# Taps of the last strip's second tile: three fp32r passes over high and low parts in place of plain fp32 products

### What does this kernel compute?

```python
def _L0_conv_ref(x, fft_filter, w_in, w_dw, w_out):       # x: (2, 384, 256, 256) fp32
    t = jnp.einsum('bchw,oc->bohw', x, w_in)
    tp = t.reshape(b, hid, hb, P, wb, P)                   # 8 x 8 patches
    tf = jnp.fft.rfft2(tp, axes=(3, 5)) * fft_filter[None, :, None, :, None, :]
    t = jnp.fft.irfft2(tf, s=(P, P), axes=(3, 5)).reshape(b, hid, h, w)
    t = jax.lax.conv_general_dilated(t, w_dw, ..., padding='SAME', feature_group_count=hid)   # 3 x 3, per channel
    x1, x2 = t[:, :hid // 2], t[:, hid // 2:]
    g = jax.nn.gelu(x1, approximate=False) * x2
    return jnp.einsum('bchw,oc->bohw', g, w_out)

x = x + _L0_conv_ref(_gn(x), ...)                          # group norm over 32 groups, eps 1e-5
```

### What does the change do?

The taps and the second tile of `t_buf` for the last two strips are split in high and low parts of type fp32r, and each product of a diagonal and a shifted window becomes three: high by high, low by high, high by low. ScalarE makes 18 diagonals where it made 9, and copies the high part of the tile (18 rows of 130 for the last full strip, 4 rows for the one after it); VectorE subtracts it to get the low part. The new tiles lie over buffers that are free by then (`xt`, `bx_hi` and `bx_lo`, `tf`), which adds waits: ScalarE's copy waits for the last mixing product (`a_done`), VectorE's subtraction for the last inverse transform (`d_done`). The split of the taps themselves is done on VectorE during the statistics.

```diff
@@ -320,11 +320,17 @@
         g1_lo = sb("g1_lo", [P, SR, SIDE], F32R)
         g2 = sb("g2", [P, SR, SIDE], F32R)
         y = sb("y", [P, KT, SR, SIDE])
+        with nc.sbuf_tensor("tap_diags", [P, 2, 9, P], F32R) as tap_diags:
+            pass
         xt = sb("xt", [P, XRING, UNIT, CH])
+        with nc.sbuf_tensor("t1_hi", [P, SR + 2 + LAST_ROWS + 2, TW], F32R) as t1_hi:
+            pass
         bx_hi = sb("bx_hi", [P, BXRING, CH], F32R)
         bx_lo = sb("bx_lo", [P, BXRING, CH], F32R)
         tmp = sb("tmp", [P, TMPS, SR, SIDE])
         pool_s = sb("pool_s", [P, 2])
+        with nc.sbuf_tensor("t1_lo", [P, SR + 2 + LAST_ROWS + 2, TW], F32R) as t1_lo:
+            pass
         tf = sb("tf", [P, TFRING, CH])
         wi_hi = sb("wi_hi", [P, KT, CH], F32R)
         wi_lo = sb("wi_lo", [P, KT, CH], F32R)
@@ -338,6 +344,8 @@
         dftt_s = sb("dftt_s", [P, P])
         taps = sb("taps", [P, KT, 10])
         beta = sb("beta", [P, KT])
+        tap1_hi = sb("tap1_hi", [P, 9], F32R)
+        tap1_lo = sb("tap1_lo", [P, 9])
         mv = sb("mv", [P, KT, 2])
         off = sb("off", [P, 3, KT])
         gst = sb("gst", [P, 12])
@@ -396,6 +404,9 @@
         pool_step = sem("pool_step")
         center_ready = [sem(f"center_ready{k}") for k in range(KT)]
         diag_made = sem("diag_made")
+        tap1_split = sem("tap1_split")
+        t1_hi_made = sem("t1_hi_made")
+        t1_lo_made = sem("t1_lo_made")
         summed = sem("summed")
         tap = [sem(f"tap{k}") for k in range(KT)]
         gelu_ready = sem("gelu_ready")
@@ -440,9 +451,14 @@
                     (centers if (di, dj) == (0, 0) else by_dmas if by_dma else others).append(op)
             return centers, by_dmas, others
 
-        def tap_diag(tap):
-
-            return xt[:].rearrange("p u q c -> p (u q c)")[:, tap * P:(tap + 1) * P]
+        def t1_rows(S):
+
+            return slice(0, SR + 2) if S < OWN else slice(SR + 2, SR + 2 + LAST_ROWS + 2)
+
+        def t1_of(S):
+
+            rows = t1_rows(S)
+            return t_buf[:, S % 2, 1, 0:rows.stop - rows.start, :]
 
         def tmp_of(w, k, i):
 
@@ -789,9 +805,9 @@
 
             def sum_taps(w):
 
-                pe.wait_ge(diag_made, 9)
-                pe.wait_ge(emptied, t_there(w))
-                pe.wait_ge(halo_ready, win_strip(w) * KT)
+                pe.wait_ge(diag_made, 18)
+                pe.wait_ge(t1_lo_made, win_strip(w) - OWN + 2)
+                first = t1_rows(win_strip(w)).start
                 for n, (r0, r1) in enumerate(chunks(w)):
                     use = USE["taps", w, n]
 
@@ -799,9 +815,11 @@
                     o = bank(use)[:, 0:(r1 - r0) * SIDE].rearrange("p (r c) -> p r c", c=SIDE)
                     for tap in range(9):
                         di, dj = tap // 3, tap % 3
-                        mm = nc.tensor.matmul(o, tap_diag(tap),
-                                              t_buf[:, win_strip(w) % 2, 1, r0 + di:r1 + di, dj:dj + SIDE],
-                                              start=(tap == 0), stop=(tap == 8))
+                        rows = slice(first + r0 + di, first + r1 + di)
+                        hi, lo = t1_hi[:, rows, dj:dj + SIDE], t1_lo[:, rows, dj:dj + SIDE]
+                        nc.tensor.matmul(o, tap_diags[:, 0, tap], hi, start=(tap == 0), stop=False)
+                        nc.tensor.matmul(o, tap_diags[:, 1, tap], hi, start=False, stop=False)
+                        mm = nc.tensor.matmul(o, tap_diags[:, 0, tap], lo, start=False, stop=(tap == 8))
                     mm.then_inc(summed, 1)
 
 
@@ -919,9 +937,19 @@
 
 
                 act.wait_ge(b_done, PAIRS)
-                for n in range(9):
-                    nc.scalar.activation(tap_diag(n), minus_one[:].bitcast(F32), ACT.Copy,
-                                         scale=taps[:, 1, n:n + 1]).then_inc(diag_made, 1)
+                act.wait_ge(tap1_split, 2)
+                for half, of in enumerate((tap1_hi[:].bitcast(F32), tap1_lo[:])):
+                    for n in range(9):
+                        nc.scalar.activation(tap_diags[:, half, n], minus_one[:].bitcast(F32), ACT.Copy,
+                                             scale=of[:, n:n + 1]).then_inc(diag_made, 1)
+
+            def leading_t1(S):
+
+
+                act.wait_ge(emptied, t_whole(S))
+                act.wait_ge(halo_ready, S * KT)
+                act.wait_ge(a_done, PAIRS)
+                nc.scalar.activation(t1_hi[:, t1_rows(S)], t1_of(S), ACT.Identity).then_inc(t1_hi_made, 1)
 
             def evacuate_taps(w, n):
 
@@ -1048,8 +1076,9 @@
 
                     c2_next, g2_next = halves(center, w + 1, 2), halves(gelu, w + 1, 2)
                     between = (
-                        (c2, l1, [], [], [make_diag]),
-                        ([], g2nd, h0 + h1 + h2, c2_next, l2 + g0 + c1[:1] + g2_next + c1[1:]),
+                        (c2, l1, [], [], [lambda: leading_t1(OWN - 1), make_diag]),
+                        ([], g2nd, h0 + h1 + h2 + [lambda: leading_t1(OWN)], c2_next,
+                         l2 + g0 + c1[:1] + g2_next + c1[1:]),
                         MOST * ([],),
                         MOST * ([],),
                     )
@@ -1112,6 +1141,10 @@
                     rows = slice(P - LO if k else 0, P)
                     nc.vector.tensor_tensor(lo[rows], wo_raw[rows, k], hi[rows].bitcast(F32),
                                             ALU.subtract).then_inc(wo_split, 1)
+                nc.vector.tensor_copy(tap1_hi[:], taps[:, 1, 0:9]).then_inc(tap1_split, 1)
+                dve.wait_ge(tap1_split, 1)
+                nc.vector.tensor_tensor(tap1_lo[:], taps[:, 1, 0:9], tap1_hi[:].bitcast(F32),
+                                        ALU.subtract).then_inc(tap1_split, 1)
                 dve.wait_ge(filter_made, 1)
                 nc.vector.tensor_copy(fil[:], ps[:, 7, 0:CH]).then_inc(fil_ready, 1)
 
@@ -1333,6 +1366,15 @@
                     lo, whole, hi = (owned(w, at[:, *area(w)]) for at in (g2[0:LO], acc[P - LO:P, 2], g2[P - LO:P]))
                     nc.vector.tensor_tensor(lo, whole, hi.bitcast(F32), ALU.subtract).then_inc(g2_ready, 1)
 
+            def rest_of_t1(S):
+
+
+                dve.wait_ge(t1_hi_made, S - OWN + 2)
+                dve.wait_ge(d_done, KT * GROUPS_X + 1)
+                dve.wait_ge(tf_ready, PAIRS)
+                nc.vector.tensor_tensor(t1_lo[:, t1_rows(S)], t1_of(S), t1_hi[:, t1_rows(S)].bitcast(F32),
+                                        ALU.subtract).then_inc(t1_lo_made, 1)
+
             def plus_x(w, i):
 
                 m, n = divmod(i, len(chunks(w)))
@@ -1362,7 +1404,9 @@
                 if w == NW - 3:
                     c, a, half = window(w)
                     own_rests = [lambda w=w, k=k: rest_of_g(w, k) for k in (2, 1)]
-                    ops = c[:2] + rests[1:] + c[2:] + a[:3] + half[:1] + a[3:] + own_rests[:1]
+                    lows = [lambda S=S: rest_of_t1(S) for S in (OWN - 1, OWN)]
+                    ops = c[:2] + rests[1:] + c[2:] + a[:3] + half[:1] + lows[:1] + a[3:6] + lows[1:] + a[6:]
+                    ops += own_rests[:1]
                 elif w == NW - 2:
                     c, a, products = window(w)
                     c_last, a_last, last_products = window(NW - 1)
```

### What does the profiler show before the change?

The page is one execution under the profiler, slowest core; times in us unless marked ns, Lnnn a source line. Parts: engine busy times, 40 slices in busy tenths (PEclk is TensorE's granted clock), DMA queues, the critical chain, the costliest instruction groups (busy, mean ns, idle before and its releaser), DMA issues.

```text
span 930.2 us, 9965 instructions; the slowest of 8 cores (911.0 to 930.2 us)
## 1 busy us (share of the span) xinstructions
PE 628.4 (68%) x3629; PEld 573.3 (62%) x3629; DVE 801.5 (86%) x939; ACT 409.1 (44%) x698; POOL 72.4 (8%) x83
## 2 busy tenths in 40 slices
PE   0165500000020099998988999999999999999997
PEld 0155400000020088898988999999999999998455
DVE  4688889788978738999999999999999999997883
ACT  0033300000010002546767678688787777765322
POOL 0000000000000000010230120120110101200001
PEclk9975555555555589999999999999999999988887
DMA  8999999999999800055698898898896987797607
GB/s 268 322 325 329 332 323 306 338 342 340 341 339 339 264 1 1 18 88 79 151 180 136 182 230 201 201 231 195 213 232 159 258 205 195 170 222 160 195 1 220
DMA packets 60484, 200.76 MB, mean 216 GB/s; under 512 B 27716, under 2 KB 29844, under 8 KB 41492
## 3 DMA queue, kind: packets, MB, share of 16 engines
q1 hardware_dynamic: 42340, 151.56, 49.8%
q0 software_dynamic: 18096, 48.57, 29.0%
HBM read 149.58 MB, written 25.36 MB: 188 GB/s over the span
## 4 chain that ended last, share of the span: by engine, by line
PE 30%; DMA 28%; DVE 27%; issue 9%; ACT 3%; SPq 1%; POOL 0%; DVEq 0%; ACTq 0%
DMA t_buf<-in_x_all 23%; DVE acc L1284 12%; DVE y L1169 8%; PE ps L748 6%; DMA acc<-tmp 5%; PE ps L802 5%; PE ps L711 4%; PE ps L712 3%; PE ps L713 3%; PE ps L680 3%; DVE tf L1240 2%; DVE acc L1299 1%; PE ps L779 1%; PE ps L783 1%; PE ps L782 1%
## 5 line engine op out<-in xcount | busy, mean ns | idle before, releaser
L1284 DVE SCALAR_TENSOR_TENSOR acc<-t_buf,taps,acc 128x2032 f32<-128x2032 f32 (+5 forms) x216 | 385.7, 1790 | 6.5 <-ACT acc L952 2.8
L1169 DVE BATCH_NORM_STATS2 y<-t_buf 128x6 f32<-128x512 f32 x366 | 224.2, 680 | 61.9 <-DMA t_buf<-in_x_all 56.9
L680 PE MATMUL ps<-dft_s,xt 128*128 128x128 f32 x822 | 132.0, 304 | 156.5 <-DMA xt<-in_x_px 156.5
L680 PEld LDWEIGHTS ps<-dft_s,xt 128*128 128x128 f32 x822 | 128.2, 220 | 163.0 <-DMA xt<-in_x_px 158.0
L711 PE MATMUL ps<-wi_hi,bx_hi 128*128 128x384 f32 x345 | 127.3, 369 | 1.5 <-DVE tf L1240 1.3
L845 ACT ACTIVATE bx_hi<-ps 128x384 fp32r<-128x384 f32 x115 | 56.7, 493 | 162.8 <-PE ps L680 159.6
L712 PE MATMUL ps<-wi_lo,bx_hi 128*128 128x384 f32 x345 | 117.4, 340 | 0.0
L713 PE MATMUL ps<-wi_hi,bx_lo 128*128 128x384 f32 x345 | 117.3, 340 | 0.0
L748 PE MATMUL ps<-dftt_s,tf 128*128 128x128 f32 (+1 forms) x816 | 108.7, 279 | 10.0 <-DVE tf L1240 10.0
L748 PEld LDWEIGHTS ps<-dftt_s,tf 128*128 128x128 f32 x816 | 105.9, 195 | 12.7 <-DVE tf L1240 12.6
L873 ACT ACTIVATE t_buf<-ps,beta 128x512 f32<-128x512 f32 (+1 forms) x102 | 69.7, 684 | 74.5 <-PE ps L748 74.1
(11 more groups left out here) (100 smaller groups left out, 794.5 us busy)
## 6 DMA issues: line engine op xcount, KB each, us to landing
t_buf<-in_x_all SPq DMA_DIRECT2D x88, 1024.0 KB, 16.1
xt<-in_x_px SPq DMA_DIRECT2D x68, 384.0 KB, 7.1
y<-in_x_own POOLq DMA_DIRECT2D x18, 1024.0 KB, 12.1
out<-y SPq DMA_DIRECT2D x18, 1024.0 KB, 7.2
tmp<-tmp POOLq DMA_DIRECT2D x12, 1024.0 KB, 8.2
acc<-tmp POOLq DMA_DIRECT2D x12, 1024.0 KB, 9.6
t_buf<-in_x_all SPq DMA_DIRECT2D x8, 256.0 KB, 14.6
y<-in_x_own POOLq DMA_DIRECT2D x3, 600.0 KB, 15.1
```

What stands on the lines that cost most here:

```text
L680: mm = nc.tensor.matmul(dft_bank(n)[:, k * P:(k + 1) * P], xt[:, u % XRING, q, k * P:(k + 1) * P], dft_s[:], start=(k == 0), stop=(k == KT ...
L1169: ins = nc.vector.bn_stats(bnst[:, at:at + 6], ring[:, n % RING, i * BN:(i + 1) * BN])
L1284: nc.vector.scalar_tensor_tensor(dst, src, weight, dst, ALU.mult, ALU.add).then_inc(tap[k], 1)
```

### How fast was the old version?

| what | value |
| --- | --- |
| time, median of 3 runs | 916.41 us (916.3 to 929.61) |
| the profiled execution, its slowest core (core 0) | span 930.2 us, granted clock 0.827 |
| cores 2 to 7 of the same execution | 911.0 to 917.3 us, clock 0.847 to 0.862 |
| TensorE products, core 0 | 628.4 us, 68% |
| VectorE, core 0 | 801.5 us, 86% |
| ScalarE, core 0 | 409.1 us, 44% |
| the 90 products at L802, core 0 | 42.7 us busy |
| granted clock, 848 to 891 us, core 7 and core 0's from 862 to 891 us | 0.96 and 0.81 |

### What was expected?

VectorE, not TensorE, was taken to bound the stage, so the 8.7 us saving ends in a wait. The shift, 5.1 + 0.3 + 3.4 less 1.69, is 7.1 us, shrinking to 5 to 6 at the end: 921.5 us, range 917 to 925.

### What happened to the run time?

Slower: a run takes 1.2% more time than it did.

The changed kernel takes 926.5 us (median of 4 runs, 925.71 to 927.32) against 916.36 us before. The ratio is 1.012, with a 95% interval of 1.0102 to 1.0137, so 10 to 11 us are lost (the interval reaches from 9 to 13). The ratio compares fast executions alone, without the one of 929.61 us before, so it is not quite the quotient of the medians. Measured again on another chip it took 924.57 us against 914.21 us: 1.0112 (1.0094 to 1.013). The forecast was 921.5 us, with a range of 917 to 925: slower was right, the size was about half of what came.

A forecast was written before the change was run, and what follows sets the result against it.

The forecast's parts named there:

- ScalarE's queue ahead of the first output bank: After the last mixing product, ScalarE's copy and eighteen diagonals delay the first bank's emptying to near 847.8 us from 841.1.
- the size of the shift: Delay of VectorE's work in the last windows: 5.1 + 0.3 + 3.4, less 1.69 us idle filled, is 7.1 us.
- The saving on TensorE ends in a wait: Last two windows: TensorE's 8.7 us saving ends waiting for VectorE, which idles only 6.05 us between 850 and 901.
- Three passes take 26 us: TensorE's tap sums on core 7: 34.79 us at about four passes become 26 us at three, 8.7 us less.
- The stall is some 5 us: TensorE fills three output banks in 3.5 us, then stands still some 5 us; everything behind the eighth output product moves.
- VectorE's low parts add 3.4 us, and the shift becomes 7.1: VectorE's subtractions behind its product at 850.50: 2.6 us plus 0.8 us for the small strip; total shift 7.1 us.
- The end moves by 5 to 6 us: Last idle, ScalarE copy and three evacuations absorb some shift; last output products and the end come about 5 to 6 us later.

### Why the prediction had the direction and the cause, but half the size

The main cause of the 10 us is what was forecast: ScalarE's queue ahead of the first output bank. The high copy waits for the last mixing product, and the 18 diagonals follow before any bank is emptied. TensorE fills its three banks and stands still for 4.58 us, VectorE's first gated product comes 6.4 us late, and VectorE bounds what follows (it idles 0.48 and 1.68 us from there to its last small gated product). Two runs show it from both sides. The kernel before with ScalarE's copy and diagonals alone, in the same place, was 0.76% slower (7 us, interval 0.48 to 1.04%), and its last VectorE addition came 7.3 us later; the whole change moves that point by 7.8 us. The changed kernel with its diagonals spread behind the emptied banks, two at a time, lost only 0.37% (0.07 to 0.67%) in place of 1.2%.

The step that failed is the size of the shift. The prediction put it at 7.1 us, let it shrink to 5 to 6 us at the last output products, and took all behind them as fixed. Measured, it was 8.2 us, 7.0 us at the last output products and 9.9 us at the end.

Point by point:

- "The saving on TensorE ends in a wait" was right. With only five of nine taps summed in the kernel before, the sums took 15.5 us less and the time did not move (1.0003, interval 0.9979 to 1.0027, so 2 us less at most; the last addition came 2.5 us earlier). The chain of waits of the kernel before does run through the sums, but a chain shows one path, not how close the next is: VectorE had 2.88 us of idle time left at that point. In the changed kernel TensorE waits 4.04 us for a bank right behind its shorter sums.
- "Three passes take 26 us" was too good: they took 28.8. The Trainium skill says in "FP8 and Floating Point Precision", TensorE Precision Notes, that a true fp32 product is four passes; this trace agrees roughly: 34.79 us for 40.5 full-width products (nine taps, 4.5 banks of 512 columns) are 0.86 us each, 3.7 times the 0.233 us at which the fp32r passes start, each with its own weight load. If they are four passes, one takes 0.215 us. That saves 6 us, not 8.7, and since the saving is worth little here, the error cost the forecast next to nothing.
- "The stall is some 5 us" was nearly right (4.58), since the copy took 2.17 us and not the 2.6 estimated from the GELU's rate. What it left out is the clock: the shift was taken to be this stall alone. The granted clock of TensorE was 1.00 up to the gap, then 0.54 for 3.6 us behind it, close to its lower level of 1.2 GHz, and that made another 1.7 us, so the first gated product came 6.4 us late and not 5.1. "TensorE: Matmul & The Clock Gate" in the Trainium skill, What's actually happening, names the two levels, 1.2 GHz idle and 2.4 GHz busy, and this trace agrees with both.
- "VectorE's low parts add 3.4 us, and the shift becomes 7.1" was right as a sum: they took 2.60 and 0.69 us, with 0.48 us of waiting, and the shift was 8.2 us, more by 1.1 us, which is the step before. With the low parts left out and the stall kept, the last addition came 0.9 us earlier (1.7 us if the later start of that run is allowed for); left out of the kernel with spread diagonals, 2.4 us earlier by the medians of two executions on two chips (77.3 us with them, 74.9 without, but 77.0 to 77.1 on three of the eight cores without). So they are a second term, and a small one, whose size the scatter between cores leaves open.
- "The end moves by 5 to 6 us" is the term of the sum that was mis-sized most: it moved by 9.9 us on the core compared, so 4 to 5 us were missed. The last output products start 7.0 us late, for the reasons above. Then TensorE, idle 3.51 us before them, in place of 2.83, runs them longer at the lower clock: 6.3 us at 0.51 against 4.1 us at 0.58 before, which gives 1.3 us more. And from VectorE's last addition to the end of the core it takes 5.0 us in place of 3.4. Neither was in the forecast, because the tail was taken as fixed. Of the miss some 1.1 us lie in the shift, up to 1 us in how little of it was given back, 1.3 us in this clock and 1.6 us behind the last addition.

Not settled is the last of these. The tail behind the last addition, as the difference of the medians of both points, is 4.8 to 5.7 us in every kernel with fp32r sums. So it is in the one with spread diagonals and no low parts, whose last addition comes as early as before and which is still 0.29% (0.16 to 0.41%) slower. It is 3.6 to 3.9 us in those with plain fp32 sums. The traces show one thing that goes with it: in all kernels with fp32r sums, which have 45 more matmuls, a further transfer of 16 KB, of kind instruction and so most likely of the program's code, starts 0.9 to 2.7 us before the last addition ends, among the last stores, and the stores' last packet comes 4.1 to 4.5 us behind the addition, against 2.5 to 2.7 us. With five of nine taps such a transfer came 20 us earlier, and the tail was short. So the length of the program, and not the product form, may be what costs these 1.6 us; that is argued from the traces and not shown, as no run moved the transfer alone.

### What carries over to other kernels?

Work added for a faster matmul form (splits, more diagonals) lands in the fixed order of another engine; look at what that engine has to empty next, and put the new work behind it or between. Price a stall of TensorE with the half-clock stretch behind it, here 4.58 us of idle time and 1.7 us more. And before shortening an engine's work that stands on the chain, leave part of it out once: five of nine taps showed in one run that 15 us of it were worth some 2 us at most.

### What did the runs show of the hardware that I had not expected?

- An fp32r pass of 512 columns with its own weight load takes 0.233 us at full clock, a plain fp32 product of as many columns 0.86 us (0.215 us a pass if it is four). Three passes cost 81 to 83% of a plain product, not 75% (28.8 us against 34.79).
- TensorE ran at full clock up to its gap of 4.58 us and at 0.54 of it for 3.6 us behind it; the gap of 3.51 us near the end was followed by 6.3 us at 0.51, the 2.83 us gap of the kernel before by 4.1 us at 0.58.
- Diagonals of 128 columns cost ScalarE 0.30 us each, and two of them fit behind each emptied bank (banks are emptied every 1.17 us) without stopping TensorE: it had no idle time over these products, and the first gated product was 0.9 us later than before.
- A transfer of 16 KB of kind instruction (queue q8) took 0.9 to 1.9 us and fell among the last stores on all 40 traced cores of the kernels with fp32r sums; there the stores' last packet ended 1.4 to 2.0 us later behind the last addition than in the others.
